# Graph attention: scores computed for two groups of edges at a time, with a deeper ring of rows

**Profiler page.** One profiled execution on the slowest core, in us unless ns is written; L12 is line 12 of the kernel. 1 busy time (PEld: TensorE's weight loads), 2 busy tenths in 40 slices (PEclk: granted clock), 3 DMA queues, 4 the chain that ended last, 5 costly groups with the idle time before them and its releaser, 6 DMA issues. The chain is left out here.

```text
span 8107.8 us, 60034 instructions
## 1 busy us (share of the span) xinstructions
PE 3841.4 (47%) x13692; PEld 2698.9 (33%) x13692; DVE 3766.3 (46%) x8097; ACT 1644.7 (20%) x6746; POOL 5567.4 (69%) x5895
## 2 busy tenths in 40 slices
PE   4003016666567777885565520000036666755554
PEld 2001014444456666443444320000024453334333
DVE  6002004333356666542323258888877776232323
ACT  0000001111100000120000034444446663100000
POOL 5777767777777777317777717777757772477775
PEclk8556557777789999987766765555569998867677
DMA  3002012222266666543333346666666664333334
GB/s 119 3 3 67 3 37 104 105 106 106 106 198 205 204 204 203 117 156 102 102 103 103 100 58 200 202 200 202 202 160 196 200 195 139 124 103 103 103 103 92
DMA packets 422849, 1041.23 MB, mean 128 GB/s; under 512 B 160844, under 2 KB 185712, under 8 KB 415858
## 3 DMA queue, kind: packets, MB, share of 16 engines
q0 software_dynamic: 227264, 560.82, 24.7%
q1 hardware_dynamic: 195250, 476.71, 18.2%
HBM read 719.15 MB, written 318.00 MB: 128 GB/s over the span
## 5 line engine op out<-in xcount | busy, mean ns | idle before, releaser
L889 POOL DMA_INDIRECT rel_rows<-relation_rows,rel_ring_row x1664 | 1630.2, 980 | 942.0 <-issue 503.5
L901 PE MATMUL rel_sums<-rel_rows,rel_hot 128*128 128x256 f32 x3328 | 1260.0, 544 | 923.6 <-DMA rel_rows<-relation_rows,rel_ring_row 923.6
L901 PEld LDWEIGHTS rel_sums<-rel_rows,rel_hot 128*128 128x128 f32 x3328 | 859.4, 271 | 1324.5 <-DMA rel_rows<-relation_rows,rel_ring_row 1165.1
L1886 POOL DMA_INDIRECT nmax_rows<-messages,nmax_ring_row x832 | 866.2, 1041 | 396.7 <-issue 252.3
L925 DVE TENSOR_TENSOR g_acc<-rel_sums,g_acc 128x256 f32 x832 | 352.9, 424 | 1416.3 <-PE rel_sums L901 1354.2
L790 POOL DMA_INDIRECT both_rows<-batch_normed,both_ring_row x832 | 827.1, 994 | 253.7 <-issue 243.7
L718 POOL DMA_INDIRECT rows_by_src<-spread_rows,spread_ring_place x832 | 805.6, 968 | 275.5 <-issue 253.0
L578 POOL DMA_INDIRECT records_by_dst<-sort_ring_rec,sort_ring_place x784 | 774.9, 988 | 254.0 <-issue 238.2
L693 PE MATMUL spread_p_r<-g_big,spread_hot_t 128*128 x1664 | 588.1, 515 | 395.6 <-ACT spread_hot_t L632 395.6
L2043 POOL TENSOR_SCALAR att_hot<-g_iota,g_rec 128x128 f32<-128x128 f32 x832 | 573.5, 705 | 195.5 <-PE att_sums L2093 155.8
L807 PE MATMUL both_sums<-both_rows,both_hot 128*128 128x257 f32 x1664 | 465.1, 427 | 255.6 <-DMA both_rows<-batch_normed,both_ring_row 255.3
(11 more groups left out here) (433 smaller groups left out, 5809.9 us busy)
## 6 DMA issues: line engine op xcount, KB each, us to landing
kept_rows<-nmax_rows SPq DMA_DIRECT2D x208, 528.0 KB, 3.2
att_rows<-kept_rows SPq DMA_DIRECT2D x208, 528.0 KB, 3.8
both_out_rows<-rows_by_src SPq DMA_DIRECT2D x208, 520.0 KB, 3.7
rel_rows<-relation_rows,rel_ring_row POOLq DMA_INDIRECT x1664, 2.8
att_local_row<-local_of_edge SPq DMA_DIRECT2D x52, 512.0 KB, 5.0
relation_rows<-mix_table SPq DMA_DIRECT2D x25, 1024.0 KB, 3.9
relation_rows<-fin_table SPq DMA_DIRECT2D x25, 1024.0 KB, 3.9
rows_by_src<-spread_rows,spread_ring_place POOLq DMA_INDIRECT x832, 2.4
```

The source lines that it names most:

```text
L889: pool.indirect_dma_start(rows[:, j, 0:words], None, table, bass.IndirectOffsetOnAxis(ap=ring_row[:, j:j + 1], axis=0)).then_inc(landed[r] ...
L901: last = nc.tensor.matmul(sums[:, 2 * r + q // 2, 0:width], hot[:, j, :], rows[:, j, :], start=q % 2 == 0, stop=q % 2 == 1)
L1886: pool.indirect_dma_start(rows[:, j, :], None, msg_dram.ap(), bass.IndirectOffsetOnAxis(ap=ring_row[:, j:j + 1], axis=0)).then_inc(landed[ ...
```

**Old kernel.**

| what | value |
|---|---|
| median of three runs | 8109.15 us |
| profiled execution, its own time | 8109.52 us |
| profiled execution, span | 8107.8 us |
| first to last one-hot of the attention stage (L2043, GpSimd) | 6002.9 to 6732.1 us |
| busy over the whole span: PE, DVE, ACT, POOL | 47%, 46%, 20%, 69% |
| PE busy in this stage: sums (L2093) | 439.0 us |
| ACT busy in this stage: weighting (L2059) | 418.2 us |

**Computes.**

```python
src = jnp.concatenate([edge_index[0], loop]); dst = jnp.concatenate([edge_index[1], loop])
s_i = jnp.einsum('hnd,hd->nh', logx, att[:, :DH])
s_j = jnp.einsum('hnd,hd->nh', logx, att[:, DH:])
alpha = jax.nn.leaky_relu(s_i[dst] + s_j[src], 0.2)
m = jax.ops.segment_max(alpha, dst, num_segments=n)
a = jnp.exp(alpha - m[dst])
ssum = jax.ops.segment_sum(a, dst, num_segments=n)
a = a / jnp.clip(ssum[dst], MIN_NORM)
xj = jnp.take(logx, src, axis=1).transpose(1, 0, 2)
out = jax.ops.segment_sum(xj * a[:, :, None], dst, num_segments=n)
```

**Change tried.** Scores are made for two groups (a pair) by one set of four operations with twice the elements, after every even group, for the pair that follows. TensorE makes the look-ups four groups ahead, eight at once after every even group. ScalarE takes the exponential of a group before it weights the group ahead of it. VectorE's two chunks are weighted by one operation of 512 elements per partition. The rows move into the second half of a large buffer that is free in this stage, in a ring of six groups; the rings of weighted rows and of one-hot matrices still have four.

```diff
@@ -1968,22 +1968,24 @@
     TURN = 2 * RING
     TURNS = CH // GRP // TURN
     WIDE = RING * GRP
+    GROUPS = CH // GRP
+    FETCHED = 6
     with ExitStack() as ctx:
         m = Mem(nc, ctx, "att")
-        rows = m.sb("rows", [P, BODY, H * SEG])
-        head_rows = rows[:].rearrange("p c (h w) -> p c h w", w=SEG)
+        rows = g.big[:, T * D:T * D + FETCHED * GRP * H * SEG].rearrange("p (c w) -> p c w", w=H * SEG)
+        head_rows = rows.rearrange("p c (h w) -> p c h w", w=SEG)
         weighted = m.sb("weighted", [P, BODY, W])
         local_row = m.sb("local_row", [P, 2, WIDE * P], BF16)
         hot_t = m.sb("hot_t", [P, 2, WIDE * P], BF16)
         hot = m.sb("hot", [P, BODY, P])
-        seen = m.sb("seen", [P, GRP, 2 * H])
-        alpha = m.sb("alpha", [P, 2, GRP, H])
+        seen = m.sb("seen", [P, 2 * GRP, 2 * H])
+        alpha = m.sb("alpha", [P, 2, 2 * GRP, H])
         sums = m.ps("sums", [P, 4, 512])
         p_s = m.ps("p_s", [P, 2, 512])
         (shared, hot_ready, turned_ready, looked, alphas, exps, ready, summed, added, vec, psum_free) = (
             m.sem(n) for n in ("shared", "hot_ready", "turned_ready", "looked", "alphas", "exps", "ready",
                                "summed", "added", "vec", "psum_free"))
-        landed = [m.sem(f"landed_{r}") for r in range(RING)]
+        landed = [m.sem(f"landed_{r}") for r in range(FETCHED)]
         local_in = [m.sem(f"local_in_{u}") for u in range(2)]
         own_in, emptied = m.sem("own_in"), m.sem("emptied")
         block = ctx.enter_context(nc.Block())
@@ -1993,34 +1995,36 @@
 
         @block.sync
         def _(sp):
-            def stream(i, r):
-                sp.dma_start(rows[:, r % RING * GRP:(r % RING + 1) * GRP, :],
-                             kept_at[:, bass.ds(i * (TURN * GRP) + r * GRP, GRP), :]).then_inc(landed[r % RING], 16)
+            def stream(n):
+                s = n % FETCHED * GRP
+                sp.dma_start(rows[:, s:s + GRP, :], kept_at[:, n * GRP:(n + 1) * GRP, :]
+                             ).then_inc(landed[n % FETCHED], 16)
+
+            def next_rows(n):
+                if n + FETCHED < GROUPS:
+                    sp.wait_ge(ready, n + 1)
+                    sp.wait_ge(shared, n + 1)
+                    stream(n + FETCHED)
 
             def stream_locals(i, u):
                 sp.dma_start(local_row[:, u % 2, :], local_at[bass.ds(i * (2 * WIDE * P) + u * (WIDE * P), WIDE * P)]
                              .partition_broadcast(P)).then_inc(local_in[u % 2], 16)
 
+            def turn_of(i):
+                for r in range(TURN):
+                    u = i * 2 + r // RING + 2
+                    if r % RING == 0 and u < 2 * TURNS:
+                        sp.wait_ge(turned_ready, u - 1)
+                        stream_locals(0, u)
+                    next_rows(i * TURN + r)
+
             stream_locals(0, 0)
-            for r in range(RING):
-                stream(0, r)
+            stream(0)
+            stream(1)
             stream_locals(0, 1)
-            for r in range(RING, TURN):
-                if r == RING:
-                    sp.wait_ge(turned_ready, 1)
-                    stream_locals(0, 2)
-                sp.wait_ge(ready, r + 1 - RING)
-                sp.wait_ge(shared, r + 1 - RING)
-                stream(0, r)
-            def turn_of(i, last=False):
-                for r in range(TURN):
-                    if r % RING == 0 and not (last and r == RING):
-                        sp.wait_ge(turned_ready, i * 2 + r // RING)
-                        stream_locals(i, r // RING + 1)
-                    sp.wait_ge(ready, i * TURN + (r + 1 - RING))
-                    sp.wait_ge(shared, i * TURN + (r + 1 - RING))
-                    stream(i, r)
-            for i in range(1, TURNS // 2):
+            for n in range(2, FETCHED):
+                stream(n)
+            for i in range(TURNS // 2):
                 turn_of(i)
             sp.wait_ge(emptied, 1)
             for h in range(H):
@@ -2030,9 +2034,8 @@
                 sp.dma_start(g.y[0:tail, T - 1, of], msg_dram.ap()[(T - 1) * P:(T - 1) * P + tail, at]
                              ).then_inc(own_in, 16)
                 sp.dma_start(g.y[tail:LAST, T - 1, of], msg_dram.ap()[(T - 1) * P + tail:N, at]).then_inc(own_in, 16)
-            for i in range(TURNS // 2, TURNS - 1):
+            for i in range(TURNS // 2, TURNS):
                 turn_of(i)
-            turn_of(TURNS - 1, last=True)
             sp.wait_ge(own_in, 16 * 3 * H)
 
         @block.gpsimd
@@ -2046,60 +2049,59 @@
 
         @block.scalar
         def _(act):
-            for i in range(TURNS):
-                for r in range(TURN):
-                    at = r % RING * GRP
-                    act.wait_ge(alphas, i * TURN + (r + 1))
-                    act.wait_ge(summed, i * TURN + (r + 1))
-                    nc.scalar.activation(weighted[:, at:at + GRP, D:W], alpha[:, r % 2, :, :],
-                                         ACT.Exp).then_inc(exps, 1)
-                    act.wait_ge(exps, i * TURN + (r + 1))
-                    for q in range(at + GRP - SHARE, at + GRP):
-                        for h in range(H):
-                            last_one = nc.scalar.activation(weighted[:, q, h * DH:(h + 1) * DH],
-                                                            head_rows[:, q, h, 0:DH], ACT.Copy,
-                                                            scale=weighted[:, q, D + h:D + h + 1])
-                    last_one.then_inc(shared, 1)
+            def expose(n):
+                at = n % RING * GRP
+                of = n % 2 * GRP
+                act.wait_ge(alphas, n // 2 + 1)
+                act.wait_ge(summed, n + 1)
+                nc.scalar.activation(weighted[:, at:at + GRP, D:W], alpha[:, n // 2 % 2, of:of + GRP, :],
+                                     ACT.Exp).then_inc(exps, 1)
+
+            expose(0)
+            for n in range(GROUPS):
+                if n + 1 < GROUPS:
+                    expose(n + 1)
+                act.wait_ge(exps, n + 1)
+                for q in range(GRP - SHARE, GRP):
+                    to, at = n % RING * GRP + q, n % FETCHED * GRP + q
+                    for h in range(H):
+                        last_one = nc.scalar.activation(weighted[:, to, h * DH:(h + 1) * DH],
+                                                        head_rows[:, at, h, 0:DH], ACT.Copy,
+                                                        scale=weighted[:, to, D + h:D + h + 1])
+                last_one.then_inc(shared, 1)
 
         @block.tensor
         def _(pe):
-            def look(i, r, tiles):
-                pe.wait_ge(turned_ready, i * 2 + (r // RING + 1))
+            tiles = []
+
+            def look(n):
+                if n % TURN == 0:
+                    tiles[:] = tiles_of(nc, mybir.EngineType.PE, g.pair_tile[0], n * (GRP // 2), TURN * GRP // 2)
+                pe.wait_ge(turned_ready, n // RING + 1)
                 for q in range(GRP):
-                    at = (r % RING * GRP + q) * P
-                    last = nc.tensor.matmul(p_s[:, r % 2, PARTS * q:PARTS * (q + 1)],
-                                            hot_t[:, r // RING % 2, at:at + P],
-                                            g.sm3[:, bass.ds(tiles[q // 2], 1), :].rearrange("p t s -> p (t s)"),
-                                            start=True, stop=True)
+                    at = (n % RING * GRP + q) * P
+                    to = PARTS * (n % 2 * GRP + q)
+                    last = nc.tensor.matmul(p_s[:, n // 2 % 2, to:to + PARTS], hot_t[:, n // RING % 2, at:at + P],
+                                            g.sm3[:, bass.ds(tiles[n % TURN * 2 + q // 2], 1), :]
+                                            .rearrange("p t s -> p (t s)"), start=True, stop=True)
                 last.then_inc(looked, 1)
 
-            def tiles_at(i):
-                return tiles_of(nc, mybir.EngineType.PE, g.pair_tile[0], i * (TURN * GRP // 2), TURN * GRP // 2)
-
-            def turn_of(i, tiles, last_turn=False):
-                for r in range(TURN):
-                    n = i * TURN + (r + 1)
-                    if r < TURN - 1:
-                        look(i, r + 1, tiles[2 * r + 2:2 * r + 4])
-                    elif not last_turn:
-                        tiles = tiles_at(i + 1)
-                        look(i, r + 1, tiles[0:2])
-                    pe.wait_ge(hot_ready, n)
-                    pe.wait_ge(ready, n)
-                    pe.wait_ge(shared, n)
-                    pe.wait_ge(psum_free, n)
-                    for q in range(GRP):
-                        c = r % RING * GRP + q
-                        last = nc.tensor.matmul(sums[:, 2 * (r % 2) + q // 2, 0:W], hot[:, c, :], weighted[:, c, :],
-                                                start=q % 2 == 0, stop=q % 2 == 1)
-                    last.then_inc(summed, 1)
-                return tiles
-
             pe.sem_inc(summed, RING)
```

(59 more changed lines are left out.)

**Effect.** The kernel now needs 1.6% less time.

The kernel with the change takes 7973.12 us (median of four runs, 7972.09 to 7975.06) against 8107.7 us for the kernel before (8100.96 to 8111.31). The ratio is 0.984, 95% interval 0.9828 to 0.9852: 134.6 us less.

What follows compares the result with a forecast made beforehand. The prediction took VectorE's own sequence in the attention stage as the bound. Savings of 0.3, 0.16 and 0.07 us per group, counted as 208 groups x 0.5 = 104 us, gave 8005 us, range 7960 to 8060.

Steps and rivals of the forecast that it cites:

- Reading VectorE as the bound at 73% busy: Attention stage: VectorE, busy 2.61 of 3.59 us per group, sets the pace, since its idle time comes from itself.
- 0.3 us per group from the scores: VectorE's score operations: about 0.85 us per group becomes 1.1 us for two groups at once, 0.3 us less per group.
- 0.16 from the halved wait after them: VectorE's 0.33 us wait between last score operation and first addition comes half as often, 0.16 us less per group.
- 0.07 from the merged weighting: VectorE's weighting: one operation in place of two of 451 ns saves perhaps 0.07 us per group.
- the reduction from 0.55 to 0.5: VectorE was to fall by 0.55 us per group to roughly 3.05; the sum counted 208 groups x 0.5 us.
- GpSimd as the next floor: Attention stage: GpSimd's 2.76 us per group is the next limit, so more than 0.8 us cannot be won.
- Earlier exponentials would let VectorE start without delay: ScalarE's exponentials, now a group early, let VectorE start weighting without delay; no separate size given.
- The way to the other side: VectorE waits for row transfers, bunched looks delay TensorE's sums: stage 0.1 us per group longer, 8130 us; slower: 0.04.

**Why the prediction was right.**

**The main cause.** VectorE's own sequence of operations sets the pace of the attention stage, before and after the change, although VectorE is busy only 73% of the time in it. The change shortened that sequence. With VectorE's scores and weighting cut back to their old small operations, and all else of the change left in, the kernel took 8089.7 us: 116.6 of the 134.6 us were lost again. With a quarter of GpSimd's work left out, the kernel before took 8109.0 us (8107.33 us for the kernel before, run beside it) and the changed one 7978.22 us (7973.12 us with all of the work): neither became faster.

**Reading VectorE as the bound at 73% busy: right.** The forecast rested on idle time that VectorE makes itself, 0.33 us between the last score operation and the first addition, and 1.28 us at each register load. A sum over VectorE's lines of the stage shows where its time went (us, before and after; neighbouring operations overlap a little, so the columns add up to slightly more than the stretch of 731 and 598 us):

| VectorE in the stage | before | after | difference |
|---|---|---|---|
| four score operations, busy | 169.3 | 101.9 | -67.4 |
| idle before the last three of them | 21.2 | 10.5 | -10.7 |
| weighting, busy | 170.4 | 145.2 | -25.2 |
| additions, busy | 177.2 | 177.1 | -0.1 |
| idle before the additions | 84.2 | 60.0 | -24.2 |
| idle before the weighting | 59.4 | 60.8 | +1.4 |
| one-hot builds with the idle before | 49.7 | 46.7 | -3.0 |
| idle before the reduction | 19.4 | 14.2 | -5.2 |
| sum | 750.8 | 616.4 | -134.4 |

Busy and idle time add up to the stretch on any engine, so the sum alone names no bound. What does is whom the idle time waited for. Without the register loads, of which 29.8 us are booked to ScalarE's exponential in the changed kernel, other engines and transfers held VectorE up for only 24.3 us before (10.1 for look-ups, 9.4 for rows, 3.2 for the index rows of its one-hot builds, 1.6 for sums) and 30.1 us after (15.9 for sums, 14.2 for rows). The others waited longer for VectorE. In the kernel before, from 6012 to 6743 us (who waited for whom, us in total, times, longest):

```profile
ACT att_weighted L2054 <- DVEq L2139: 259.1, 206, 10.2
...
PE att_sums L2093 <- DVE att_weighted L2148: 147.5, 94, 2.9
```

The first line is ScalarE's exponential waiting for VectorE's scores, the second TensorE's sums waiting for VectorE's weighting.

**The sizes: a little too small.** The forecast was 8005 us in a range of 7960 to 8060; it took 0.3 us per group from the scores, 0.16 from the halved wait after them and 0.07 from the merged weighting. That is 0.53 together; the forecast wrote 0.55 and counted 0.5. The gain was 0.65 us per group. Measured over 208 groups the scores gave 0.375 us (67.4 and 10.7 us), the idle time before the additions 0.12 and the weighting 0.12; small differences elsewhere make up the rest. Three terms were mis-sized. One set of scores for a single group was put at 0.85 us where it took 0.93 on average (169.3 and 21.2 us over 206 sets), so replacing two sets saves more. The weighting was left at a guess of 0.07 us. And the wait of 0.33 us between the scores and the additions was read as one per group, but stood in three groups of four, 156 times, since in the fourth a one-hot build comes between; it fell from 52.7 to 14.1 us, 0.19 us per group, of which 15.9 us of waiting for TensorE's sums, where 1.6 had been, took 0.07 back. No run bore out the reduction from 0.55 to 0.5. The range was met because the mechanism was right; that the sums' wait, which stood in no term, made up for part of the two low ones is luck.

**GpSimd as the next floor: near.** The forecast said that GpSimd's 2.76 us per group would be the next limit. The period came down to 2.89 us and GpSimd ran for 25 us at a time without a gap. That record alone reads as a new bound, and the 7978.22 us with a quarter of its work left out show that it isn't one by itself: VectorE's sequence holds the same pace. GpSimd's time per group also isn't a constant, as the last section shows.

**Earlier exponentials would let VectorE start without delay: not borne out.** The forecast put no time on this, and none came: with the exponential put back in its old order the kernel took 7975.26 us, against 7973.12 us. The profile of the kernel before shows no wait of VectorE for an exponential that could have gone.

**The way to the other side, a wait for rows and sums delayed by bunched look-ups, priced at 0.1 us per group: it came in part and was outweighed.** The wait of the score reduction for rows is 14.2 us in the whole stage, two waits, one of them of 11.5 us, against 9.4 before, and no wait of VectorE for look-ups is left. The wait for TensorE's sums did grow, by 14.3 us or 0.07 us per group; whether the bunched look-ups cause it was not tested. DMA moved 242 GB/s in place of 200 in the middle of the stage.

**What to carry to other kernels.**

An engine can set the pace at 73% busy: add up its own sequence for one period, with its short gaps, register loads and small operations, before calling it slack. Where operations of 16 elements per partition cost nearly as much as those of 32 (175 to 219 ns against 192 to 239 ns here), batch them across groups, and give the producers of their inputs the look-ahead that the batch needs, or part of the time saved comes back as a wait (6.8 us of 18.4 where the weighting alone was merged in the kernel before). A releaser's name is not a cause, nor is an engine without gaps a bound: put the order back or take a quarter of its work away, and look at the time.

**What the runs showed of the hardware.**

GpSimd's one-hot operation has a median of 601 ns in both kernels, but its mean rose from 705 to 728 ns. It was 666 ns in the changed kernel with VectorE's small operations put back, so the size of VectorE's operations alone does not set it: the kernel before has the same small ones. Single operations of the changed kernel, from the timeline of GpSimd (start, duration):

```profile
6399.41 0.60 POOL L2046 TENSOR_SCALAR att_hot<-g_iota,g_rec 128x128 f32<-128x128 f32 x1
6399.99 1.11 POOL L2046 TENSOR_SCALAR att_hot<-g_iota,g_rec 128x128 f32<-128x128 f32 x1
...
6402.81 0.60 POOL L2046 TENSOR_SCALAR att_hot<-g_iota,g_rec 128x128 f32<-128x128 f32 x1
6403.39 0.95 POOL L2046 TENSOR_SCALAR att_hot<-g_iota,g_rec 128x128 f32<-128x128 f32 x1
```

The two long ones lie across VectorE's weightings of 6400.01 and 6403.18 us, which kept their 0.69 us; in between GpSimd is back at 0.60. This holds over the whole stage of the changed kernel: of 832 one-hot operations 256 took over 650 ns, of which 206 overlap a weighting and 50 one of VectorE's own one-hot builds, and the 451 that overlap neither average 600 ns. So (728 - 601) x 4 = about 0.5 us of GpSimd's 2.83 us per group is time lost to VectorE, an estimate, and its "busy" includes it. The Trainium skill, "SBUF — State Buffer", section "Who interferes with whom", says that a VectorE instruction with two SBUF inputs contends with a GpSimd instruction that reads SBUF, and that whoever comes first keeps the shared port while the other is blocked. The trace agrees that they contend. On the order it agrees for all but the closest meetings. The 119 one-hot operations that a weighting met after their first 0.1 us kept 601 ns, while the 87 that it met within that 0.1 us averaged 1089 ns although the records start them ahead, as with the one that starts 0.02 us ahead here. That a weighting which comes second is blocked the trace hardly shows: the twelve that began 0.1 to 0.2 us into a one-hot operation averaged 765 ns, but the 99 that began 0.3 to 0.4 us into one took 692 ns, no more than the two that met none.

Unexpected too was that the 1.28 us for loading 16 tile numbers into registers stay as they were, once in eight groups, and are booked to another engine as soon as something else happens to end during them.
